# Taps of a causal convolution read from PSUM, and the layer norm's statistics placed later in VectorE's order

## What was changed

The copy into pre is gone: the three taps read the projection's PSUM bank itself, each over the columns that lie inside the step (253, 254 or 255 of each batch's 256). What the last three columns of the step before add to the first three is made on GpSimd once a step (carry_over, five small operations), and added to acc on VectorE ahead of the first tap. All three taps of an X block now stand in one VectorE slot, the first of them ahead of times_cb, and the projection that next needs the bank waits for the last tap instead of for ScalarE. In the slot table X and GU stand further apart, and three DN blocks stand elsewhere. In the overlapped steps the layer norm's statistics move from slots 8 to 11 to slots 18 to 21, and its normalisations from slots 15 to 18 to slots 24 to 27.

```diff
@@ -38,9 +38,10 @@
 WROW = RPP * SEG
 
 
-FILL_SSD = {0: ("T", 0), 2: ("DT", 0), 3: ("X", 0), 4: ("GU", 0), 7: ("X", 1), 9: ("GU", 1), 11: ("DN", 0),
-            12: ("X", 2), 14: ("GU", 2), 16: ("DN", 1), 17: ("X", 3), 19: ("GU", 3), 20: ("DN", 2), 22: ("X", 4),
-            24: ("GU", 4), 26: ("DN", 3), 27: ("X", 5), 29: ("GU", 5), 31: ("DN", 4)}
+FILL_SSD = {0: ("T", 0), 2: ("DT", 0), 3: ("X", 0), 5: ("GU", 0), 8: ("X", 1), 10: ("GU", 1), 11: ("DN", 0),
+            13: ("X", 2), 14: ("DN", 1), 15: ("GU", 2), 18: ("X", 3), 19: ("DN", 2), 20: ("GU", 3), 22: ("X", 4),
+            24: ("GU", 4), 25: ("DN", 3), 27: ("X", 5), 29: ("GU", 5), 31: ("DN", 4)}
+
 
 FILL_ALONE = dict(enumerate([
     ("T", 0), ("DT", 0), ("X", 0), ("W", "gate"), ("W", "up"), ("X", 1), ("GU", 0), ("C", 0), ("GU", 1),
@@ -57,8 +58,8 @@
 SCAN_SLOT = {True: 13, False: 12}
 DECAY_SLOT = {True: 15, False: 14}
 SPLIT_SLOT = 18
-STAT_SLOT = {True: 8, False: 24}
-NORM_SLOT = {True: 15, False: 30}
+STAT_SLOT = {True: 18, False: 24}
+NORM_SLOT = {True: 24, False: 30}
 RESIDUAL_SLOT = 5
 
 POOL_M = (3, 9, 12, 15, 17, 23, 25)
@@ -129,6 +130,11 @@
 def pj_freed(B, upto, by_act):
 
     return sum((k in BY_ACT) == by_act for k, _ in PJ[B][:upto + 1])
+
+
+def x_freed(s, j):
+
+    return CB * s + j + 1
 
 
 N_ACT, N_DVE = pj_freed(True, NPJ - 1, True), pj_freed(True, NPJ - 1, False)
@@ -259,7 +265,8 @@
         mv = sb("mv", [P, NQ, 2])
         rstd = sb("rstd", [P, NQ])
         xnt_h, xnt_l = sb("xnt_h", [P, KT, ST], F32R), sb("xnt_l", [P, KT, ST], F32R)
-        pre = sb("pre", [P, 2, BATCH, CONV_K - 1 + ST_B])
+        carry = sb("carry", [P, CB, BATCH, CONV_K - 1])
+        cstep = sb("cstep", [P, CB, BATCH, CONV_K - 1])
         halo = sb("halo", [P, CB, BATCH, CONV_K - 1])
         acc = sb("acc", [P, CB, ST])
         u = sb("u", [P, CB, ST])
@@ -356,7 +363,7 @@
         set_dve set_act pad_zero in_high in_low out_w w_trans w_high w_low
         spline_gate spline_up spline_down
         xn_ready var_ready rstd_ready xnt_high pj_done pj_act pj_dve
-        tap_done silu_tanh u_ready gate_tanh f_used o_used
+        tap_done carry_ready silu_tanh u_ready gate_tanh f_used o_used
         dt_exp dt_log ad_ready scan_done dt_ready decay_ready exp_acum parts_ready
         st_parts st_exp ld_rows ld_e pattern
         tt_psum tt_ready g_psum gm_ready b_psum b_ready et_psum et_ready
@@ -538,7 +545,10 @@
                 n = pj_index(B, kind, j)
                 if n >= PJ_BANKS[B]:
                     before = PJ[B][n - PJ_BANKS[B]]
-                    pe.wait_ge(sm["pj_act" if before[0] in BY_ACT else "pj_dve"], pj_count(s, B, *before))
+                    if before[0] == "X":
+                        pe.wait_ge(sm["tap_done"], x_freed(s, before[1]))
+                    else:
+                        pe.wait_ge(sm["pj_act" if before[0] in BY_ACT else "pj_dve"], pj_count(s, B, *before))
                 elif B:
 
                     pe.wait_ge(sm["pj_dve"], N_DVE * s)
@@ -676,6 +686,7 @@
 
                         pe.wait_ge(sm["pj_dve"], N_DVE)
                         pe.wait_ge(sm["pj_act"], N_ACT)
+                        pe.wait_ge(sm["tap_done"], CB)
                     for q in range(NQ):
                         last = nc.tensor.matmul(pseg[0][:, q * P:(q + 1) * P], u[:, XB, cols(q)],
                                                 u[:, XB + 1, cols(q)], start=True, stop=True)
@@ -835,19 +846,15 @@
                 elif kind == "X":
                     act.wait_ge(sm["pj_done"], pj_made(s, B, "X", j))
 
-                    if j >= 2 or B:
-                        act.wait_ge(sm["tap_done"], CB * s + j - 1)
                     if j == 0 and B:
 
                         act.wait_ge(sm["u_ready"], CB * s)
+                        act.wait_ge(sm["carry_ready"], s)
                     bank = pj[pj_bank(B, "X", j)]
                     batches = bank[:].rearrange("p (b t) -> p b t", b=BATCH)
 
-                    n = st.did(nc.scalar.activation(pre[:, j % 2, :, 0:CONV_K - 1], halo[:, j], ACT.Copy))
-                    nc.scalar.activation(pre[:, j % 2, :, CONV_K - 1:], batches, ACT.Copy)
-
-                    nc.scalar.activation(acc[:, j, :], bank[:], ACT.Identity, bias=cb[:, j:j + 1],
-                                         scale=cw[:, j, CONV_K - 1:CONV_K])
+                    n = st.did(nc.scalar.activation(acc[:, j, :], bank[:], ACT.Identity, bias=cb[:, j:j + 1],
+                                                    scale=cw[:, j, CONV_K - 1:CONV_K]))
                     st.wait(n)
                     nc.scalar.activation(halo[:, j], batches[:, :, ST_B - CONV_K + 1:],
                                          ACT.Copy).then_inc(sm["pj_act"], 1)
@@ -1068,12 +1075,21 @@
 
             def tap(s, B, j, k):
 
+                a = acc[:, j, :].rearrange("p (b t) -> p b t", b=BATCH)
+                x_in = pj[pj_bank(B, "X", j)][:].rearrange("p (b t) -> p b t", b=BATCH)
                 if k == CONV_K - 2:
                     dve.wait_ge(sm["pj_act"], pj_count(s, B, "X", j))
+                    if s:
+                        if j == 0:
+                            dve.wait_ge(sm["carry_ready"], s)
+                        first = a[:, :, 0:CONV_K - 1]
+                        tapped[j] = st.did(V.tensor_tensor(first, first, carry[:, j], ALU.add))
+                        st.wait(tapped[j])
                 else:
                     st.wait(tapped[j])
-                a = acc[:, j, :].rearrange("p (b t) -> p b t", b=BATCH)
-                ins = V.scalar_tensor_tensor(a, pre[:, j % 2, :, k:k + ST_B], cw[:, j, k:k + 1], a, ALU.mult, ALU.add)
+                late = CONV_K - 1 - k
+                a = a[:, :, late:]
+                ins = V.scalar_tensor_tensor(a, x_in[:, :, 0:ST_B - late], cw[:, j, k:k + 1], a, ALU.mult, ALU.add)
                 if k:
                     tapped[j] = st.did(ins)
                 else:
@@ -1152,6 +1168,8 @@
                     q, g = divmod(k, G)
                     if A and k == 0:
                         step(s, A, B, "T", 0)
+                    x_now = FILL[B].get(k - 1, NOTHING)
+                    x_now = x_now[1] if A and x_now[0] == "X" else None
                     if B and k < NQ * G:
                         if g == 4:
                             dve.wait_ge(sm["o_psum"], NQ * r + q + 1)
@@ -1163,6 +1181,8 @@
                             dve.wait_ge(sm["s_decayed"], NQ * r + q + 1)
                             V.tensor_tensor(state[q % 2][:], state[q % 2][:], pm[:],
                                             ALU.add).then_inc(sm["s_ready"], 1)
+                        if x_now is not None:
+                            tap(s, B, x_now, 2)
                         if k not in POOL_M:
                             dve.wait_ge(sm["l_ready"], 32 * r + k + 1)
                             times_cb(V, k).then_inc(sm["m_dve"], 1)
@@ -1178,12 +1198,14 @@
                                 last = V.tensor_tensor(res[:, 2 * t:2 * t + 2, :], res[:, 2 * t:2 * t + 2, :], pd[t],
                                                        ALU.add)
                             last.then_inc(sm["evac_done"], 1)
+                    if A and x_now is not None:
+                        if not (B and k < NQ * G):
+                            tap(s, B, x_now, 2)
+                        tap(s, B, x_now, 1)
                     if A and k > 1 and FILL[B].get(k - 1, NOTHING)[0] not in (None, "X"):
                         step(s, A, B, *FILL[B][k - 1])
-                    for k_tap in range(CONV_K - 1):
-                        item = FILL[B].get(k - 1 - (CONV_K - 2 - k_tap), NOTHING)
-                        if A and item[0] == "X":
-                            tap(s, B, item[1], k_tap)
+                    if A and x_now is not None:
+                        tap(s, B, x_now, 0)
                     if not B:
                         if k == NORM_PARTS_SLOT:
                             norm_parts()
@@ -1317,6 +1339,24 @@
                                  ALU.mult).then_inc(sm["ad_ready"], 1)
                 Gp.tensor_scalar(tt_f[0:HEADS, :], dz[0:HEADS, :], 0.5, None, ALU.mult).then_inc(sm["dt_ready"], 1)
 
+            def carry_over(s):
+
+                pool.wait_ge(sm["pj_act"], pj_count(s, s > 0, "X", CB - 1))
+                if s:
+                    pool.wait_ge(sm["tap_done"], CB * s + CB)
+                n = CONV_K - 1
+                for k in range(n):
+                    w = bass.AP(cw, k, [[CB * CONV_K, P], [CONV_K, CB], [0, BATCH], [0, n - k]])
+                    out = cstep if k else carry
+                    ins = Gp.tensor_tensor(out[:, :, :, 0:n - k], halo[:, :, :, k:n], w, ALU.mult)
+                    link(ins)
+                    if k:
+                        part = carry[:, :, :, 0:n - k]
+                        ins = Gp.tensor_tensor(part, part, cstep[:, :, :, 0:n - k], ALU.add)
+                        if k < n - 1:
+                            link(ins)
```

(4 more changed lines are left out.)

## What the kernel has to compute

```python
xn = layernorm(x)
gate, hBC, dt = split(xn @ in_proj_w.T)            # 512, 512 + 2*128, 32 columns
hBC = silu(causal_conv(hBC, conv_w, K=4) + conv_b) # one filter of 4 taps for each channel
xs, B, C = split(hBC)                              # 512, 128, 128
y = chunked_scan(xs, B, C, softplus(dt), A) + D * xs
y = rmsnorm(y * silu(gate)) @ out_proj_w.T
ffn = (silu(xn @ gate_w.T) * (xn @ up_w.T)) @ down_w.T   # weights from splines
out = x + y + ffn
```

## Where the time went without the edit

| | before |
|---|---|
| median of 3 runs | 945.83 us (943.67 to 947.4) |
| profiled execution, its own time | 940.94 us |
| span of the profile | 939.2 us |
| TensorE busy | 819.2 us (87%) |
| VectorE busy | 673.2 us (72%) |
| ScalarE busy | 561.8 us (60%) |
| GpSimd busy | 392.3 us (42%) |
| mean granted TensorE clock | 0.973 |

### Profiler output for the unedited kernel

The page is one execution under the profiler, slowest core; times in us unless marked ns, Lnnn a source line. Parts: engine busy times, 40 slices in busy tenths (PEclk is TensorE's granted clock), DMA queues, the critical chain, the costliest instruction groups (busy, mean ns, idle before and its releaser), DMA issues.

```text
span 939.2 us, 14331 instructions
## 1 busy us (share of the span) xinstructions
PE 819.2 (87%) x5257; PEld 563.4 (60%) x5257; DVE 673.2 (72%) x999; ACT 561.8 (60%) x1052; POOL 392.3 (42%) x329
## 2 busy tenths in 40 slices
PE   1989728999889998999889998899889998999776
PEld 1468615668556774668556775568556775668434
DVE  6267517977599757977599757977599757876665
ACT  1475127773767547773767547773767547763682
POOL 4050908621466028621466028621466028621352
PEclk9999959999999999999999999999999999999998
DMA  4340310030200311030200311030200300030100
GB/s 143 145 148 1 53 31 1 3 47 13 68 1 8 54 35 33 4 49 11 68 1 8 55 34 35 1 48 13 68 1 8 54 27 20 8 47 9 46 1 23
DMA packets 29590, 33.41 MB, mean 36 GB/s; under 512 B 7376, under 2 KB 24272, under 8 KB 29136
## 3 DMA queue, kind: packets, MB, share of 16 engines
q1 hardware_dynamic: 29520, 32.50, 14.8%
HBM read 23.81 MB, written 8.68 MB: 35 GB/s over the span
## 4 chain that ended last, share of the span: by engine, by line
PE 63%; DVE 22%; issue 5%; POOL 4%; ACT 3%; SPq 2%; DMA 1%; DVEq 0%; POOLq 0%; ACTq 0%
PE ps L552 26%; PE ps L560 15%; DVE acc L1076 6%; PE ps L598 6%; DVE lm L382 5%; PE ps L579 4%; PE ps L734 3%; PE ps L742 2%; PE ps L512 2%; DVE inter L1099 2%; ACT lm L897 1%; PE ps L606 1%; DVE xin L965 1%; DVE res L1178 1%; DVE inter L1104 1%
## 5 line engine op out<-in xcount | busy, mean ns | idle before, releaser
L897 ACT ACTIVATE lm<-ps 128x512 f32<-128x512 f32 x256 | 152.0, 594 | 153.4 <-PE ps L579 152.8
L382 DVE TENSOR_TENSOR lm<-lm,gm 128x512 f32<-128x512 f32 x200 | 160.3, 805 | 70.7 <-ACT lm L899 70.7
L899 ACT ACTIVATE lm<-lm 128x512 f32<-128x512 f32 x256 | 162.0, 633 | 8.0
L1076 DVE SCALAR_TENSOR_TENSOR acc<-pre,cw,acc 128x512 f32<-128x512 f32 x144 | 153.1, 1063 | 9.5 <-ACT halo L852 9.4
L598 PE MATMUL ps<-lm,xpad 128*32 128x128 f32 x2048 | 109.0, 287 | 38.0 <-DVE y L1064 27.5
L382 POOL TENSOR_TENSOR lm<-lm,gm 128x512 f32<-128x512 f32 x56 | 76.6, 1368 | 151.3 <-ACT lm L899 151.2
L560 PE MATMUL ps<-wdn,inter 128*128 128x256 f32 x512 | 128.3, 396 | 1.5 <-DVE inter L1104 1.5
L579 PE MATMUL ps<-segr,segl 128*128 128x512 bf16 x256 | 98.8, 391 | 27.3 <-DMA segr<-a_parts 19.8
L598 PEld LDWEIGHTS ps<-lm,xpad 128*32 128x32 f32 x2048 | 41.5, 108 | 126.0 <-issue 90.1
L811 ACT ACTIVATE th<-ps 128x512 f32<-128x512 f32 x96 | 57.0, 594 | 95.6 <-PE ps L552 94.6
L552 PE MATMUL ps<-xnt_h,wgu_h 128*128 128x512 f32 x256 | 111.5, 435 | 1.6 <-DVE wgu_l L1047 1.5
(11 more groups left out here) (170 smaller groups left out, 1459.3 us busy)
## 6 DMA issues: line engine op xcount, KB each, us to landing
e_sb<-e_rows SPq DMA_DIRECT2D x64, 128.0 KB, 5.3
xin<-in_hidden_states SPq DMA_DIRECT2D x16, 256.0 KB, 3.9
res<-in_hidden_states SPq DMA_DIRECT2D x16, 256.0 KB, 3.0
out<-res SPq DMA_DIRECT2D x16, 256.0 KB, 2.3
spline_w<-wv SPq DMA_DIRECT2D x3, 1032.0 KB, 5.0
segl<-a_parts SPq DMA_DIRECT2D x96, 8.0 KB
segr<-a_parts SPq DMA_DIRECT2D x96, 8.0 KB
raw_in<-in_in_proj_w SPq DMA_DIRECT2D x1, 1376.0 KB, 6.1
```

Source lines behind the costliest of these rows:

```text
L382: return eng.tensor_tensor(slot, slot, gm[:, k // G, :].unsqueeze(1).broadcast_to([P, 4, P]), ALU.mult)
L897: nc.scalar.activation(slot, pseg[k % 2][:], ACT.Relu).then_inc(sm["seg_read"], 1)
L899: nc.scalar.activation(slot, slot, ACT.Exp, scale=-1.0).then_inc(sm["l_ready"], 1)
L1076: ins = V.scalar_tensor_tensor(a, pre[:, j % 2, :, k:k + ST_B], cw[:, j, k:k + 1], a, ALU.mult, ALU.add)
```

## Measured

The kernel now needs 7.3% more time.

| | before | after |
|---|---|---|
| median of 5 runs | 945.83 us | 1012.52 us (1011.12 to 1018.31) |
| profiled execution, its own time | 940.94 us | 1018.31 us |
| span of the profile | 939.2 us | 1016.5 us |
| TensorE busy | 819.2 us (87%) | 844.5 us (83%) |
| VectorE busy | 673.2 us (72%) | 659.2 us (65%) |

The ratio is 1.073 (95% interval 1.070 to 1.076): slower by 7.3%. The span grew by 77.3 us: TensorE's time outside its matmuls by 52.0 us (120.0 to 172.0 us), and its busy time by 25.3 us for the same 5257 matmuls.

What follows compares the result with a forecast made beforehand. The prediction took TensorE to bound the kernel where the change acts, VectorE close behind. Relief of 4 to 5 us less some 3.5 us of new waiting netted about 1.2 us in each of 7 overlapped steps, 8.5 us: 937 us, range 920 to 955.

Steps and rivals of the forecast that it cites:

- TensorE bounds the kernel: Where the change acts: TensorE busy 105.4 us of 113, VectorE 86.8; idle 7.6 us is the most relief can give.
- VectorE's lag: In part of each step TensorE waits for VectorE; the chain has taps at 6.7 us (5.9%), lm products at 5.1%.
- shorter taps: VectorE's 18 taps a step, 1038 to 679 ns each: 6.5 us less; 4 to 5 us of TensorE's idle time goes.
- six small adds: On VectorE in each step: some 1.5 us, estimated as a third of a tap each, taken from the taps' 6.5 us.
- the hold: X's bank is free only after its last tap: 0.5 to 1.5 us waiting in four of six blocks, some 3.5 us a step.
- moving X, GU and DN costs nothing: In the slot table: the prediction gave no term or size for shifting these blocks.
- a wait costs its own length: TensorE's waits behind X: counted as 0.5 to 1.5 us each, with no further term for slower matmuls.
- the later statistics help a little: In the overlapped steps: the statistics leave the crowded slots; no size of their own was given.
- The strongest way to the slower side: Behind X: all four waits in full, 6 us a step, relief only 4: about 960 us; chance of slower 0.26.

## Afterwards

### Why the prediction was wrong

The prediction was 937 us, a small gain; the kernel took 1012.5 us, 7.3% more. The main cause is that an X block's PSUM bank (X is one of six blocks of the convolution's input in a step) is now held until VectorE's last tap has read it, while the projections have only two banks to share: UP, the feed-forward projection that needs that bank next, waited 58.7 us for it in the profiled execution. With ScalarE's copy put back alone, which frees the bank early, the kernel took 973.1 us against 1012.5, although the taps are slow again. Most of the remainder is put down to the new slot table, which sets X and UP further apart: put alone into the kernel before, it took 981.2 us against 943.7. Under the held bank the same table is a gain: with the old table the changed kernel took 1043.1 us, so the two costs cannot simply be added.

- **That TensorE bounds the kernel and that VectorE's lag is part of its idle time: right. That shorter taps bring 4 to 5 us of it back in each step: not shown.** Taps went from 1063 to 744 ns, and TensorE's largest wait on VectorE, that for y (the adding up of the scan's output), fell from 27.5 to 7.2 us, 2.9 us for each of 7 overlapped steps. But with the copy put back and taps of 1094 ns that wait was 7.2 us too, and with the new slot table alone it was 14.8 us, so much of its fall comes with the new order and not from the taps.
- **That six small adds cost 1.5 us a step: too little by more than half.** They took 29.6 us in 42, 4.2 us a step, up to 2259 ns for 6 elements in each partition. Both operands lie in SBUF. The length follows what GpSimd does at the time: the 8 adds that ran beside no GpSimd operation took at most 166 ns, and the six longest (2229 to 2259 ns) each lay beside two of them. Before, the 66 taps that ran beside none took at most 753 ns; the others took up to 2409 ns. The Trainium skill, page SBUF — State Buffer, section Who interferes with whom, states that a VectorE instruction with two SBUF inputs contends with a GpSimd instruction that reads SBUF, and that one with at most one such input does not (outside the two-port modes). The traces agree: taps with both tensors in SBUF took up to 2409 ns, with one in PSUM never over 751 ns, and the small add up to 2259 ns. The add stood inside the hold. With the add moved behind the last tap, the bank released ahead of it and nothing else changed, the kernel took 991.0 us, 21.5 us less.
- **That the hold costs some 3.5 us a step, 6 at most: wrong, the main term. The mechanism was right, the size was not.** The forecast set 3.9 to 5.4 us of work of ScalarE and VectorE against 2.7 to 3.9 us of TensorE's, for the four of six blocks that have no DN (a down projection) between X and UP: 0.5 to 1.5 us of waiting each. The parts that it names (0.61 us, three taps of 0.68, an add of 0.25, one or two operations of 0.7) add up to 3.6 to 4.3 us, not to 3.9 to 5.4. Measured, the wait is 8.4 us a step (58.7 over 7). In these four blocks TensorE's work came out as forecast, 3.5 us on average, but the last tap ended 5.4 us after X's matmuls, so that UP waited 2.0 us on average (0.9 to 4.5); in the two blocks with a DN it waited 0.3. Over all 42 blocks the hold is 5.5 us on average: ScalarE's two passes with 0.98 (0.78 and 0.18 us; the forecast took 0.61 from another pass and left out the second), three taps with 2.23, the add with 0.70 and some 1.6 us of other work and waiting of VectorE. A late UP also makes the next block of decays late, then ScalarE's two passes over it, then VectorE's products; one such round in the chain took 10.8 us, with TensorE idle for 1.9 of them. What this return adds was not measured apart.
- **That moving X, GU and DN costs nothing: not examined, and wrong.** The prediction looked at what stands between an X and its GU (the pair GATE and UP), and not at what was taken from between a GU and the next X. There DN had been TensorE's work while ScalarE and VectorE read GATE's bank. After, the wait for that bank rose from 10.9 to 35.6 us. With the table alone it was 30.2 us; with two DNs put back it was 10.8 us, and the kernel took 970.5 us, 10.7 us less. The rest of the table's cost, some 26 us, lies in the other shifts and was not separated.
- **That a wait costs its own length: incomplete.** TensorE's busy time rose by 25.3 us for the same matmuls. After TensorE had been idle for 2.56 us, six matmuls from 622.9 us on took 2.94 us, where six take 1.39 to 1.40 us in an undisturbed place (586 to 591 us, granted clock 1.00); the granted clock in that stretch (622.5 to 626 us) was 0.53, that is mostly the lower level of 1.2 GHz of the two. The mean over the run fell from 0.973 to 0.957.
- **That the later statistics help a little: right.** Alone they took 939.6 us against 943.7 (ratio 0.997, 0.995 to 0.999).
- **The range: too narrow on the slow side.** The strongest way to the slower side was named rightly, full waits behind X, but at 6 us a step it ended at 960 us.

What stays open: whether putting three taps into one slot ahead of the product costs or gains by itself was not tried alone. The copy put back (973.1 us) has it together with the new table and the later statistics; the new table alone took 981.2 us and the later statistics gained 4. If these simply add, no large cost is left for it, but the costs of the table and of the hold did not add. What shorter taps bring without a held bank (with a third bank, for example) was not tried either.

The Trainium skill, page Perfetto Trace Analysis, section Optimization Strategy, says that a gap which repeats on the engine that should be saturated can mean that there is not enough SBUF or PSUM for the next tile. That is the pattern here: with the old slot table under the new taps the same wait stood behind 42 of 42 X blocks.

### What to carry to other kernels

A copy out of PSUM buys more than a layout: it ends the bank's life. Before an operation is let read PSUM itself, count the banks that the producer has, follow the ring from the producer through all readers back to the producer, and compare its length with the work that stands between the two uses, for every block and with the operations' real durations. When work is moved to cover one wait, look at which wait it covered before.

### What the runs showed of the hardware that was not expected

- An add of 6 elements in each partition with both inputs in SBUF took 149 ns at best and 2259 ns at worst on VectorE, and never over 166 ns where no GpSimd operation ran beside it; the wait, not the size, is its cost.
- A tap with one operand in PSUM is no faster than one from SBUF that is left alone (733 to 751 against 742 to 753 ns beside no GpSimd operation); what it saves is the tail, up to 2409 ns.
- Most groups of six matmuls right behind waits of 0.5 to 2 us took some 1.67 us where 1.40 us is the undisturbed length, at a granted clock of 1.00 (543 to 545.2, 615 to 617 and 640 to 646 us), so that a wait costs some 0.27 us on top of itself (an estimate from these rows, in which the ends of matmuls are modelled); at the lower clock such a group took 2.94 us. The length of the wait alone does not settle which: behind waits of 2.55 us it was 1.66 us at 152.3 and 268.9 us, and behind 2.56 us it was 2.94 at 622.9 us.
